# Second attention: probabilities divided by their row sums before they are turned

### What is the reference?

```python
scores = jnp.einsum('bhqd,bhkd->bhqk', q, k) * scale
causal = jnp.tril(jnp.ones((S, S), bool))
scores = jnp.where(causal[None, None], scores, jnp.finfo(scores.dtype).min)
attn = jnp.einsum('bhqk,bhkd->bhqd', jax.nn.softmax(scores, axis=-1), v)
attn = attn.transpose(0, 2, 1, 3).reshape(B, S, Hq * hd)
hidden = hidden + attn @ o_w.T
```

### What does the change do?

The probabilities of a head are multiplied in place by the reciprocals of their row sums (`even`, on VectorE, ahead of the next head's maxima), and TensorE's turns wait for that. The four turns of the sums and their copy are gone. The output is copied out of bank 6 by ScalarE (`out2`), where VectorE multiplied it. The values' product now waits for VectorE's copy of turned blocks by itself.

```diff
 # TensorE
-                    def sums2(h):
-                        wait(pt2v_out, h + 1)
-                        wait(rden2, h + 1)
-                        for i in range(NT):
-                            last = turn(ps[:, 5, i * P:(i + 1) * P], wide(rden[:, h % 2, i:i + 1], 1, P))
-                        rd2_ps.by(last)
...
                     def values(h):
                         wait(pt2a_out, 2 * h + 2)
+                        wait(pt2v_out, h + 1)
...
-                        if h > first:
-                            sums2(h - 1)
-                        else:
+                        if h == first:
                             wait(q2T_out, last_head + 1)
-                        wait(p2_exp, NT * (h + 1))
+                        wait(even2, h + 1)
...
                         if h:
-                            wait(rd2_out, h)
+                            wait(pt2v_out, h)
                         flip(h, 1, 5, 0)
...
-                    sums2(last_head)
                     values(last_head)
...
-                    wait(rd2_out, last_head + 1)
 # ScalarE
-                    def sums_out(h):
-                        wait(rd2_ps, h + 1)
-                        if h >= 2:
-                            wait(attn2T_out, h - 1)
-                        rd2_out.by(go(rdenT[:, h % 2, :], ps[:, 5, :], ACT.Copy))
+                    def out2(h):
+                        wait(o2_ps, h + 1)
+                        if h == first and c:
+                            wait(op_ps, NT * c)
+                        attn2T_out.by(go(attnT[:, h % G2, :], ps[:, 6, :], ACT.Copy))
...
                     for h in range(first, last_head + 1):
-                        if h > first:
-                            sums_out(h - 1)
...
                         if h < last_head:
                             exps2(h + 1, [3, 2])
+                        if h > first:
+                            out2(h - 1)
...
-                    sums_out(last_head)
+                    out2(last_head)
 # VectorE
-                    def scaled(h):
-
-                        wait(o2_ps, h + 1)
-                        wait(rd2_out, h + 1)
-                        if h == first and c:
-                            wait(op_ps, NT * c)
-                        attn2T_out.by(tt(attnT[:, h % G2, :], rdenT[:, h % 2, :], ps[:, 6, :], ALU.mult))
-
-                    def sums(h):
+                    def even(h):
                         wait(p2_exp, NT * (h + 1))
-                        if h >= 2:
-                            wait(rd2_ps, h - 1)
-                        rden2.by(nc.vector.reciprocal(rden[:, h % 2, :], den[:, h % 2, :]))
+                        step(nc.vector.reciprocal(rden[:, h % 2, :], den[:, h % 2, :]))
+                        for i in reversed(range(NT)):
+                            part = prob[:, h % 2, STARTS[i]:STARTS[i] + P * (i + 1)]
+                            ins = ts(part, part, rden[:, h % 2, i:i + 1], None, ALU.mult)
+                        even2.by(ins)
...
                     for h in range(first, last_head + 1):
+                        even(h)
                         if h < last_head:
                             for i in (3, 2, 1):
                                 top2(h + 1, i)
...
-                        if h > first:
-                            scaled(h - 1)
-                        sums(h)
                         wait(pt2_ps, 3 * h + 2)
...
-                    scaled(last_head)
```

More of the change, by code:

```diff
@@ L204, in build @@
         probT2 = turned[:, 0:2 * SPAN].rearrange("p (a n) -> p a n", a=2)
-        rdenT = turned[:, 2 * SPAN:2 * SPAN + 2 * T].rearrange("p (a n) -> p a n", a=2)
         turned1 = turned[:].rearrange("p (h j g q) -> p h j g q", h=2, j=NT, g=4)
@@ L254, in build @@
         q2_ps, q2T_ps = signal("q2_ps", KV * NT), signal("q2T_ps", H2)
-        s2_ps, pt2_ps, o2_ps, rd2_ps = signal("s2_ps", H2 * NT), signal("pt2_ps", H2 * 3), signal("o2_ps", H2), signal("rd2_ps", H2)
+        s2_ps, pt2_ps, o2_ps = signal("s2_ps", H2 * NT), signal("pt2_ps", H2 * 3), signal("o2_ps", H2)
         op_ps, tokT_ps, lg_ps = signal("op_ps", KV * NT), signal("tokT_ps", ND), signal("lg_ps", 1)
@@ L258, in build @@
         ksq, k2T_out, qsq, q2T_out = signal("ksq", NT), signal("k2T_out", KV), signal("qsq", KV * NT), signal("q2T_out", H2)
-        p2_exp, pt2a_out, rd2_out = signal("p2_exp", H2 * NT), signal("pt2a_out", H2 * 2), signal("rd2_out", H2)
+        p2_exp, pt2a_out = signal("p2_exp", H2 * NT), signal("pt2a_out", H2 * 2)
         osq, on_ok, tokT_out, lexp = signal("osq", NT), signal("on_ok", NT), signal("tokT_out", ND), signal("lexp", 1)
         ksum, k2_rot, qsum, q2_rot = signal("ksum", NT), signal("k2_rot", NT), signal("qsum", KV * NT), signal("q2_rot", KV * NT)
-        nmx2, rden2, pt2v_out, attn2T_out = signal("nmx2", H2), signal("rden2", H2), signal("pt2v_out", H2), signal("attn2T_out", H2)
+        nmx2, even2, pt2v_out, attn2T_out = signal("nmx2", H2), signal("even2", H2), signal("pt2v_out", H2), signal("attn2T_out", H2)
         oadd, hid_ok, lsub, route_ok = signal("oadd", KV * NT), signal("hid_ok", 1), signal("lsub", 1), signal("route_ok", 1)
@@ L1829 @@
 V_STEPSM = 2 + NC * (TAPS - 1) + 2 * NC
-V_STEPS2 = 2 * NT + KV * NT + H2 + 10
+V_STEPS2 = 2 * NT + KV * NT + 2 * H2 + 10
 def kernel(**inputs):
```

### What did one profiled run look like?

The page is one execution under the profiler, slowest core; times in us unless marked ns, Lnnn a source line. Parts: engine busy times, 40 slices in busy tenths (PEclk is TensorE's granted clock), DMA queues, the critical chain, the costliest instruction groups (busy, mean ns, idle before and its releaser), DMA issues. The chain is left out here.

```text
span 2862.0 us, 31871 instructions
## 1 busy us (share of the span) xinstructions
PE 2257.9 (79%) x8079; PEld 1171.6 (41%) x8080; DVE 1578.4 (55%) x2471; ACT 971.9 (34%) x2343; POOL 932.4 (33%) x870
## 2 busy tenths in 40 slices
PE   2576769889998779899969889898789944888880
PEld 1222234444443344444434444454345532444540
DVE  3388855777667467774855677657444420111116
ACT  1244324333454343333723333455233311222220
POOL 0377622546512145544221546512210013000007
PEclk8776779999989899998979999989899966999995
DMA  7233412233332113333211233332101036411117
GB/s 268 82 120 128 150 44 68 81 111 133 131 113 73 48 60 118 104 125 141 101 34 68 74 118 104 129 130 75 44 30 44 1 143 228 159 52 51 59 52 231
DMA packets 109569, 287.75 MB, mean 101 GB/s; under 512 B 14017, under 2 KB 15553, under 8 KB 107217
## 3 DMA queue, kind: packets, MB, share of 16 engines
q1 hardware_dynamic: 104272, 269.00, 27.3%
q0 software_dynamic: 5120, 16.78, 1.8%
HBM read 242.86 MB, written 42.88 MB: 100 GB/s over the span
## 5 line engine op out<-in xcount | busy, mean ns | idle before, releaser
L1402 POOL TENSOR_TENSOR hc<-st,bcr 128x512 f32<-128x512 f32 x256 | 353.9, 1383 | 675.2 <-DVE st L1102 538.0
L492 PE MATMUL ps<-hc,ident 128*128 128x512 f32 x512 | 314.7, 710 | 99.3 <-POOL hc L1402 71.8
L1102 DVE TENSOR_TENSOR_SCAN st<-dA,dBu 128x512 f32<-128x512 f32 x256 | 372.9, 1457 | 30.3 <-issue 0.5
L454 PE MATMUL ps<-wring,xT 128*128 128x512 f32 x768 | 348.4, 604 | 3.3 <-ACT xT L905 3.3
L454 PE MATMUL ps<-wring,attnT 128*128 128x512 f32 x640 | 280.5, 594 | 10.0 <-DVE attnT L1141 6.3
L1097 DVE TENSOR_TENSOR dBu<-du,bcr 128x512 f32<-128x512 f32 x256 | 212.2, 829 | 63.9 <-POOL du L1389 39.2
L820 ACT ACTIVATE dA<-dtv,a_neg 128x512 f32<-128x512 f32 x256 | 182.6, 721 | 161.4 <-POOL du L1389 98.2
L449 PE MATMUL ps<-ident,prob 128*128 128x128 f32 x1280 | 204.0, 289 | 34.6 <-ACT turned L971 29.9
L1755 DVE TENSOR_TENSOR hmid<-gact,ps 128x352 f32<-128x352 f32 x39 | 20.3, 521 | 379.1 <-ACT gact L1683 320.1
L454 PEld LDWEIGHTS ps<-wring,xT 128*128 128x128 f32 x768 | 146.2, 194 | 188.1 <-issue 186.9
L449 PEld LDWEIGHTS ps<-ident,prob 128*128 128x128 f32 x1280 | 160.1, 149 | 121.9 <-issue 70.2
(11 more groups left out here) (187 smaller groups left out, 3439.0 us busy)
## 6 DMA issues: line engine op xcount, KB each, us to landing
bcr<-bc_scratch SPq DMA_DIRECT2D x256, 512.0 KB, 3.7
wring<-in_qw SPq DMA_DIRECT2D x16, 1024.0 KB, 5.1
wring<-in_ow SPq DMA_DIRECT2D x16, 1024.0 KB, 6.2
wgu<-in_wgu SPq DMA_DIRECT2D x8, 1408.0 KB, 6.9
slot_scratch<-x SPq DMA_DIRECT2D x1, 9984.0 KB, 32.6
xin<-slot_scratch SPq DMA_DIRECT2D x39, 256.0 KB, 2.6
y_scratch<-yo SPq DMA_DIRECT2D x39, 256.0 KB, 2.0
wring<-in_kvw SPq DMA_DIRECT2D x8, 1024.0 KB, 8.6
```

The costliest lines, as they stand in the source:

```text
L454: last = mm(dst, lhs(k), rhs(k), start=(k == 0), stop=(k == n - 1))
L492: ya_ps.by(mm(ps[:, 7, :], ident[:], hc[:, i % RING, :], start=(n == 0), stop=(n == NS - 1)))
L1102: scan_ok.by(nc.vector.tensor_tensor_scan(st[:, i % RING, :], dA[:, i % AHEAD, :], dBu[:, i % 2, :], 0.0, ALU.mult, ALU.add))
L1402: hc_ok.by(tt(hc[:, i % RING, :], st[:, i % RING, :], bcr[:, i % RING, 1, :], ALU.mult))
```

### How long did it take before?

| | us |
|---|---|
| median of 3 runs (lowest, highest) | 2860.41 (2853.45, 2861.75) |
| the profiled execution's own time | 2863.85 |
| its span in the trace | 2862.0 |
| PE busy in the span | 2257.9 (79%) |
| DVE busy | 1578.4 (55%) |
| ACT busy | 971.9 (34%) |
| POOL busy | 932.4 (33%) |

### Did it help?

Change in run time: +4.3%.

| | before | after |
|---|---|---|
| median of 4 runs each, us | 2857.24 | 2979.41 |
| lowest to highest, us | 2853.45 to 2861.75 | 2977.94 to 2985.18 |
| span of the profiled execution, us | 2862.0 | 2983.4 |
| granted TensorE clock over the span | 0.894 | 0.884 |

The changed kernel takes 1.043 times as long (95% interval 1.0407 to 1.0454), 122 us more. The forecast was 2874 us.

The account below looks back on a forecast made before the run. VectorE was taken to bound the 48 heads with scan steps, TensorE and ScalarE's loop the last row's 16. +36 us from heads, about 22 given back, last row neutral: +14 us, 2874 us, between 2846 and 2900.

Parts of the forecast that it names:

- VectorE sets the pace in the 48 heads with scan steps: Heads carrying scan steps: VectorE is the fuller engine, almost without a gap, and gets busy 0.4 to 0.7 us longer each.
- In a group's first head the maxima begin some 1.9 us later: First head of a group: reciprocal and products, after all exponentials, stand ahead of the next maxima, delaying them 1.9 us.
- The four products take 1.1 to 1.4 us: VectorE, each head: four in-place products over 1,280 elements, priced from 512-element products at 0.40 to 0.54 us.
- TensorE's turns are mostly covered by the next scores and a scan step: TensorE, while its turns wait for the products: next scores and a scan step mostly fill the time; no separate size.
- The sum: Heads with scan steps: 36 at about +0.5 us and 12 first heads at +1.5 us make +36 us.
- Slack and shorter group ends give back 22 us: Heads with scan steps: VectorE's slack waiting for the values' product, and shorter group ends, return about 22 of 36 us.
- The last row is neutral: The last row's 16 heads, bound by the loop of TensorE and ScalarE: no net gain or loss from the change.
- The four turns of the sums, taken off TensorE, give 28 us: Rival: TensorE's loop sets the pace, 0.44 us a head mostly comes off, about 2840 us; chance of faster 0.25.

### Why was the prediction wrong?

The direction, slower, was right. The size was not: 2979 us against a forecast of 2874 and a range that ended at 2900.

**The main cause** is the four in-place products, which lie in series with both engines that set the pace of the head loop. With the products taken out and all else of the change kept, the kernel took 2865 us, within 0.2% of the kernel before. With the products kept on VectorE's list but written aside, so that TensorE did not wait for them, it took 2918 us. By the ratios, the products cost 118 us, and about 55 of them come from VectorE's longer list, and about 63 us from TensorE standing until they are done (its wait behind the reciprocal counted in). Each part is good to about 10 us.

**VectorE sets the pace in the 48 heads with scan steps** was right but for the count: the first three rows have 48 heads, and the first two of each row carry no steps, so it is 42. With the products aside, VectorE runs almost without a gap in the second to fourth group of a row, and one such head grew from 8.19 to 10.84 us, by the 2.64 us of its products. **In a group's first head the maxima begin some 1.9 us later** was right too: it was 1.8 us in the one compared.

**The four products take 1.1 to 1.4 us** was the first step that failed. They take 1.27 us where GpSimd is idle, in every head of the last row and in the first head of most groups. Over the 48 heads of the first three rows they take 2.3 us on average, and 3.48 us in the longest; 36 of the 48 are stretched. The forecast took the price from instructions as they stand elsewhere and did not ask what runs on GpSimd at the place where these would stand: in 20 of the 36, straight behind a scan, whose end starts GpSimd's product in the same 0.15 us; in the others, it is GpSimd's chain of operations for the next steps of the scan that runs there. With GpSimd's operations in this stage cut from 512 columns to 8, the products took 1.27 to 1.31 us in every head, and the change cost 78 us instead of 122. The cut shortens GpSimd's own work as well, so the 44 us between are not all shown to be the stretching.

The Trainium skill, in the page "SBUF — State Buffer", section "Who interferes with whom", says that VectorE and GpSimd share one pair of memory ports as an exclusive lock that the first to issue holds for its whole instruction, and that `tensor_scalar` can run in a mode that takes this pair. The trace agrees: where the first product begins 0.06 us ahead of GpSimd's operation, it takes 0.49 us as it does alone, and the one behind it, over 384 elements, takes 1.42 us instead of 0.41; GpSimd's own, begun in between, takes 1.54 us instead of 1.27.

**TensorE's turns are mostly covered by the next scores and a scan step** was the second step that failed. TensorE waited 146.6 us for the products. Cover was counted from the end of the exponentials, as if VectorE were free then; but VectorE works through its list in order, and in the second to fourth heads of a row's second to fourth group it came to the reciprocal and the products 0.8 to 3.8 us after the exponentials' end, mostly behind a scan. That place alone is not what costs so much: with the products out and the turns still behind the reciprocal, TensorE waited 33.7 us there, and the kernel, with the work saved elsewhere, came out even. The wait then runs in a circle: TensorE turns only when the products are done, VectorE copies the turned blocks only when TensorE is through (95.9 us of waiting, 64.7 without the products, 1.2 before the change), and the next scan and the next products stand behind that copy. With the stops the granted clock fell too, in two loops compared from 1.00 to 0.88 and 0.94, and behind a stop of 5.09 us the values' product took 4.36 us instead of 2.32. In the sixteen loops of four heads TensorE was busy 447 us, against 394 with the products out and the same matmuls. How much of the 122 us the clock makes by itself is not shown.

**The sum** added 0.5 us for 36 heads and 1.5 for 12 first ones. The loops of the first three rows grew by 116.9 us, 2.4 us for each of the 48 heads. **Slack and shorter group ends give back 22 us** failed as well. VectorE's wait of 80.1 us for the values' product did go, and its wait for scores fell from 92.1 to 44.9 us, but in their place it waited 71.0 us for the exponentials and 95.9 for the turns; and the stretches between the loops are only 6 us shorter in all.

**The last row is neutral** failed too: its loops grew from 99.5 to 116.2 us, with no collision at all, as the products now lie in the loop of TensorE and ScalarE. Without the products they took 95.9 us, so the products cost 20.3 us there, as much as 16 heads times 1.27. Part of it is the place: with the products aside the loops still took 109.3 us, since the next maxima stand behind the products and the exponentials behind the maxima.

**The four turns of the sums, taken off TensorE, give 28 us** was the way to a faster kernel that the prediction named. It never came off. Without the products the kernel had that saving and a VectorE product less as well, and still took 1.002 times the time before. In one head with scan steps it took 8.19 us against 8.18, as the earlier start of VectorE's next operation only met GpSimd's and stretched it from 0.82 to 1.49 us. Over all loops of the first three rows, VectorE was busy 17.7 us less and stood still 22.6 us longer.

### What carries over to other kernels?

An operation put on an engine that works in order, between a producer and the engine that sets the pace, costs its own time there and makes the other engine wait for everything ahead of it in the list; ask where in the list the producer's end falls, not only how long the operation is. Take its price with the neighbours it will have: here 1.27 us alone were mostly 2.3 to 3.5 us beside GpSimd, in 20 of 36 such heads because one event released both. And time taken off one of two engines that collide can come back as a longer collision, as it did in one head here.

### What was not expected of the hardware?

A VectorE instruction that runs beside a GpSimd one can be stretched several times: the in-place product over 384 elements took 0.41 us alone and up to 1.43 us beside GpSimd, where the whole four alone took 1.27. The GpSimd side pays less: its product of 128x512 took 1.27 us in most places and 1.54 us where it began just behind the first in-place product. With GpSimd's operations cut short, the kernel before also became faster, 2794 us against 2857. Part of that is the same collision in its scans, 2.08 us in some 60 of 256 and 1.22 without it: their busy time fell from 372.9 to 342.0 us. Part is that GpSimd's own work was shorter: VectorE's wait for what GpSimd's chain hands it fell from 39.2 to 17.1 us.
